# Two-layer graph transformer: in the second layer the scores of two heads are issued together at every second step

### What does this kernel compute?

```python
def reference(x, adj, ...):                     # x (8, 1024, 384), adj (8, 1024, 1024), float32
    x = _layernorm(x + _L0_gnn_ref(x, adj, ...))     # 8 heads of 48, scores + adj, softmax, wo, rmsnorm, FFN 1536
    x = _layernorm(x + _L1_gnn_ref(x, adj, ...))     # the layer that the change touches
    return x

def _L1_gnn_ref(g, adj, Wq, bq, Wk, bk, Wv, bv, beta):        # H = 12 heads, HD = 32
    ...
    scores = jnp.einsum('bhqd,bhkd->bhqk', q, k) / jnp.sqrt(HD)
    scores = scores + beta * adj[:, None]
    scores = jnp.where(adj[:, None] > 0, scores, -9e15)
    probs = jax.nn.softmax(scores, axis=-1)
    return jnp.einsum('bhqk,bhkd->bhqd', probs, v)...
```

### What does the change do?

In the second layer, at even `s` (so at odd `i`), TensorE issues the scores of `s` and `s + 1`, four matmuls, into the four banks; at odd `s` it issues none. Both transposes of a pair of steps and the half product with V follow one another. The wait ahead of a pair is for the sum of `s - 1` in place of `s - 2`. The late V projections of the second layer are all issued at `i = -3`, once per pass. VectorE, ScalarE and GpSimd keep their programs.

```diff
-PE_LATE = ({-3: (0, 1), -1: (2, 3)}, {-3: (1,), -2: (2, 3)})
+PE_LATE = ({-3: (0, 1), -1: (2, 3)}, {-3: (1, 2, 3)})
...
-                        if l == 1 and s < n:
+                        if l == 1 and s < n and s % 2 == 0:
                             t, h = s // HEADS[l], s % HEADS[l]
                             if s >= 2:
-                                pe.wait_ge(sum_ready, b * NSTEP + STEP0[l] + s - 1)
+                                pe.wait_ge(sum_ready, b * NSTEP + STEP0[l] + s)
...
-                            for c in range(NC):
-                                sl = slice(c * CH, (c + 1) * CH)
-                                mm = pe.matmul(ps[:, 2 * (s % 2) + c, :], stack(0, h)[:, t * P:(t + 1) * P],
-                                               stack(1, h)[:, sl], start=True, stop=True)
-                            mm.then_inc(scores_ready, 1)
+                            for j in range(2):
+                                for c in range(NC):
+                                    sl = slice(c * CH, (c + 1) * CH)
+                                    mm = pe.matmul(ps[:, 2 * j + c, :], stack(0, h + j)[:, t * P:(t + 1) * P],
+                                                   stack(1, h + j)[:, sl], start=True, stop=True)
+                                mm.then_inc(scores_ready, 1)
```

### What does the profiler show before the change?

The page is one execution under the profiler, slowest core; times in us unless marked ns, Lnnn a source line. Parts: engine busy times, 40 slices in busy tenths (PEclk is TensorE's granted clock), DMA queues, the critical chain, the costliest instruction groups (busy, mean ns, idle before and its releaser), DMA issues.

```text
span 4896.1 us, 123624 instructions
## 1 busy us (share of the span) xinstructions
PE 4594.5 (94%) x44044; PEld 3926.1 (80%) x44044; DVE 3034.3 (62%) x5730; ACT 3026.1 (62%) x5863; POOL 1245.9 (25%) x1439
## 2 busy tenths in 40 slices
PE   2999999989999899999999999999999999999998
PEld 2888878878788787887878878788787887878877
DVE  2554866548664585645856468564685646856477
ACT  2653966539675495744957459573595736946378
POOL 1022420234202341034410334103431034301342
PEclk9999999999999999999999999999999999999999
DMA  8222131231402314023140231402414114142131
GB/s 295 59 116 75 55 100 31 115 93 37 108 28 110 97 40 105 23 110 97 41 103 23 110 99 42 106 19 110 105 36 107 63 65 113 33 105 93 40 105 57
DMA packets 138825, 400.02 MB, mean 82 GB/s; under 512 B 27904, under 2 KB 51072, under 8 KB 134656
## 3 DMA queue, kind: packets, MB, share of 16 engines
q1 hardware_dynamic: 116784, 338.70, 22.0%
q0 software_dynamic: 21456, 53.52, 4.7%
HBM read 236.01 MB, written 30.28 MB: 54 GB/s over the span
## 4 chain that ended last, share of the span: by engine, by line
issue 46%; PE 33%; POOL 8%; DMA 6%; SPq 5%; DVE 1%; ACT 1%; POOLq 0%; DVEq 0%; ACTq 0%
PE ps L1083 14%; PE ps L1066 8%; PE ps L1119 8%; SPq L376 4%; DMA arena<-stg 4%; POOL stat L457 2%; POOL O L699 1%; POOL X L695 1%; POOL O L683 1%; POOL stat L455 1%; DMA wv<-split_v 1%; PE ps L980 1%; PE ps L981 1%; PE ps L982 1%; DVE stg L499 1%
## 5 line engine op out<-in xcount | busy, mean ns | idle before, releaser
L931 DVE CUSTOM_DVE_ANT_0 T<-ps,A 128x1024 f32<-128x1024 f32 x1184 | 1446.3, 1223 | 652.1 <-PE ps L1052 482.2
L824 ACT ACTIVATE T<-T,nmax 128x1024 f32<-128x1024 f32 x1264 | 1470.0, 1163 | 23.0 <-DVE nmax L931 23.0
L1083 PE MATMUL ps<-ident,T 128*128 128x128 f32 x10112 | 1313.5, 274 | 2.0
L1083 PEld LDWEIGHTS ps<-ident,T 128*128 128x128 f32 x10112 | 1151.1, 140 | 201.0 <-issue 104.3
L812 ACT COPY PT<-ps 128x512 f32<-128x512 f32 x1280 | 747.7, 584 | 522.4 <-PE ps L1083 521.3
L1119 PE MATMUL ps<-PT,V 128*48 128x128 f32 (+1 forms) x20480 | 913.7, 275 | 5.2
L1119 PEld LDWEIGHTS ps<-PT,V 128*48 128x48 f32 (+1 forms) x20480 | 752.2, 115 | 116.3 <-issue 83.6
L1066 PE MATMUL ps<-arena 96*128 96x512 f32 x1536 | 555.4, 444 | 46.1 <-DVE O L499 23.9
L945 DVE COPY PT<-ps 128x512 f32<-128x512 f32 x768 | 526.7, 686 | 30.2 <-PE ps L1083 30.2
L1052 PE MATMUL ps<-arena 48*128 48x512 f32 x3072 | 427.1, 410 | 29.9 <-DMA arena<-stg 29.8
L528 DVE TENSOR_TENSOR hT<-V,hT 128x512 fp32r<-128x512 f32 x192 | 146.5, 766 | 494.3 <-ACT hT L855 494.3
(11 more groups left out here) (101 smaller groups left out, 6910.5 us busy)
## 6 DMA issues: line engine op xcount, KB each, us to landing
arena<-split_ff SPq DMA_DIRECT2D x96, 768.0 KB, 15.3
A<-in_adj SPq DMA_DIRECT2D x120, 512.0 KB, 3.6
wqk<-split_qk SPq DMA_DIRECT2D x100, 384.0 KB, 5.4
arena<-stg SPq DMA_DIRECT2D x200, 128.0 KB, 5.4
wv<-split_v SPq DMA_DIRECT2D x17, 1152.0 KB, 9.0
arena<-stg SPq DMA_DIRECT2D x304, 64.0 KB, 2.8
arena<-stg POOLq DMA_DIRECT2D x120, 128.0 KB, 5.0
X<-in_x SPq DMA_DIRECT2D x72, 192.0 KB, 4.1
```

Source lines behind the costliest of these rows:

```text
L824: nc.scalar.activation(t_slot(l, s), t_slot(l, s), ACT.Exp, bias=nmax[:, t, h:h + 1], scale=-1.0, accum_out=rsum[:, t, h:h + 1]).then_inc( ...
L931: nc.vector.tensor_tensor_reduce(t_slot(l, s).rearrange("p (a n) -> p a n", a=2), ps[:, 2 * (s % 2):2 * (s % 2) + 2, :], adj_rows(l, t).re ...
L1083: mm = pe.transpose(ps[:, t_bank(i, part), k * P:(k + 1) * P], t_slot(l, i)[:, kk * P:(kk + 1) * P], ident[:])
```

### How long did it take before?

| | before |
|---|---|
| median of 3 runs | 4903.62 us (4896.0 to 4911.52) |
| the profiled execution | 4901.31 us, span 4896.1 us |
| TensorE matmul / weight load | 4594.5 us (94%) / 3926.1 us (80%) |
| VectorE / ScalarE | 3034.3 us (62%) / 3026.1 us (62%) |
| scores of the second layer (L1066) | 1536 matmuls, 555.4 us busy |

### What was expected?

TensorE was taken to set the pace in the second layer's attention. Four gains and two losses of 0.10 us in six pairs leave 0.033 us a pair, 13 us in 384 pairs: 4891 us, range 4860 to 4923 us.

### What happened to the run time?

New time over old: 1.010, so slower.

The changed kernel takes 4955.59 us (median of 4, 4941.82 to 4965.24) against 4907.49 us beside it: ratio 1.010, 95% interval 1.0069 to 1.013. Timed a second time it took 4952.19 us against 4911.61 us: 1.009, 1.0073 to 1.0107. It is slower by 41 to 48 us, above the range of the prediction.

A forecast was written before the change was run, and what follows sets the result against it.

The forecast's parts named there:

- The saving of 0.10 us a pair: Second layer's attention on TensorE: second scores cost 0.45 us instead of 0.55 with one switch fewer; at most about 38 us.
- The loss in two pairs of six: Second layer's attention, pairs where VectorE also copies the odd step's second bank: length kept, some 0.10 us more lost waiting.
- The strongest way to the other side: Second layer's attention: loop of scores, sum, sum, scores adds 0.10 us to every pair, 4942 us; slower by over 0.3%: 0.23.

### Why was the prediction wrong?

The prediction was 4891 us; the kernel took 4955.59 us. **The main cause: a switch from transposes to scores costs TensorE next to nothing (0.01 us at most), so there was nothing to gain, while the scores of two heads must wait for two sums. That leaves TensorE idle where each graph's second layer starts (21 us over eight graphs in the traces, part of it at the lower clock), and the chain through both sums makes the largest part of the 18 us that the later steps lost.**

**The saving of 0.10 us a pair was the term that failed; it is zero.** The prediction took pairs of steps, 384 in all, gave four of six a gain of 0.10 us each, since one of two switches from transposes to scores goes, and charged the other two 0.10 us for a tighter wait. For the gain it read the cost of a pair's second scores, 0.55 us, from their start to that of the transposes, and took 0.10 us of it for the switch. The timeline of the kernel before around it, matmuls and weight loads:

```profile
1135.68 0.30 PEld L1066 LDWEIGHTS ps<-arena 96*128 96x128 f32 x2
1135.70 0.71 PE L1066 MATMUL ps<-arena 96*128 96x512 f32 x2
1136.02 0.37 PEld L1083 LDWEIGHTS ps<-ident,T 128*128 128x128 f32 x2
1136.25 0.27 PE L1083 MATMUL ps<-ident,T 128*128 128x128 f32 x1
```

The last transpose starts at 1135.676 in the trace, and the first score 0.028 us behind it, where transposes otherwise follow one another by 0.109 us. The score's record begins 0.08 us early, and so the first score seems to take 0.314 us instead of 0.233. The two cancel: 0.342 us either way. The load of the transposes starts at 1136.02, as the second score starts, and is done before that matmul is. By the Trainium skill, page "TensorE: Matmul & The Clock Gate", section "Architectural detail: the array is 16× 32×32, not 1× 128×128", TensorE's queue can pull weight loads ahead of matmuls in flight; the trace agrees: the load starts while the second score is in flight, and the transposes start 0.23 us behind it, the distance at which scores follow one another. The kernel before with each step's second score moved between the two halves of the transposes, so with twice as many switches, shows that a switch is free: 2.90 us from a pair's first score to its product with V with three switches back to scores, 2.90 us in the changed kernel with none. So the credit of four pairs in six falls from 0.10 us to nothing, and with it 26 us of the sum (256 pairs).

**The loss in two pairs of six was right, and nearly right in size.** They are the pairs in which VectorE also copies the second bank of the odd step. They went from 4.12 to 4.20 us; the prediction said 0.10 us. The chain is the one it named: scores, first sum, VectorE's copy, second sum, next scores. From step 8 to 84 it makes 7.6 of the 12.2 us that the trace lost. With that copy moved to ScalarE in the changed kernel these pairs took 4.01 us, the whole kernel 37.0 us less, and in the kernel before the same move took 20.3 us off, so that the gap between the two fell from 40.6 to 23.9 us (in the second layer's attention, by the traces, from 39.5 to 26.9 us).

**The other pairs lost 0.01 to 0.02 us each**: three in six went from 3.89 to 3.91 us, the fourth from 4.00 to 4.01 us. It fits the trace that the thirteenth of sixteen transposes, the first into the bank that ScalarE's copy has to leave, has its weights loaded 0.07 us late, since no scores stand between the two steps any more; the transpose behind it starts 0.02 us late. This wait was not isolated by a run.

**The start of each graph was not in the sum at all.** The prediction took one steady pair and multiplied it by 384. From the first scores to those of step 8 the eight graphs went from 140.1 to 161.4 us. There TensorE stands still 1.64 to 1.75 us ahead of the scores of step 4, for the most part until the second sum is done and with no product with V to do meanwhile; before it was 0.50 to 0.61 us. With the wait ahead of step 6 that is 13 us more idle time over the eight starts. With the start alone put back the kernel took 17.7 us more than before and the starts fell to 144.2 us; with the start alone changed it took 11.7 us more, and the trace of every later step was as before. By these timings the start costs less than the 21 us of the traces.

Part of the start's cost is the clock: in the second graph the mean granted clock over the stretch went from 0.89 to 0.78. In both kernels TensorE stands idle 6 to 7 us ahead of its first scores there, the granted clock falls to its lower level meanwhile, and the projections behind the scores start 0.32 us apart at the lower level (1.2 GHz) and 0.17 us at the upper (2.4 GHz). In the changed kernel the clock falls again behind the idle 1.75 us; it does so in three of the eight starts, and in the other five it doesn't. Over the eight starts the time at the lower level went from 36.9 to 49.9 us; half of the 13 us more, about 6.5 of the 21 us, is my estimate of what that costs, from the two distances of the projections. By the same page of the Trainium skill, section "What's actually happening", the default of the clock is the lower level and activity lifts it; the rows agree, since in this graph's start the first fall comes within an idle stretch, the second right behind one, and the clock rises while TensorE works. In two traces of the changed kernel the starts with a second fall took 21.3 to 21.5 us and those without one 19.0 to 20.2 us, against 16.9 to 18.0 us before.

**The strongest way to the other side was named but with the wrong reach.** The prediction gave 4942 us for a loop of scores, sum, sum and scores that adds 0.10 us to every pair. The loop does set the pace, in two pairs of six and at the starts, not in every pair; without the credit that was enough. That the kernel came out near this figure (4952 and 4956 us) is a coincidence of the sum: it counted every pair and no start.

**What stays open.** The traces place 39 us in the second layer's attention, 3.7 us of it behind the last pair of scores of the graphs, without a known cause; the timings give 41 and 48 us. The two halves of the change timed apart make 29.4 us, some 10 us less, which the intervals of the timings don't exclude. Executions of one and the same program spread as far: the kernel before took 4897.7 us at a mean granted clock of 0.987 and 4927.07 us at 0.979, and the profiled execution of before (0.987) is among its fastest. The rest of the first profiled difference, 16 us outside the second layer's attention, lies for the most part between the first layer's scores and the second layer's (45 us at the lower clock in the profiled execution of before, 76 us in that of after). That time is no mark of the change: over the eight traces it lies between 45 and 82 us, and the 82 us are those of the kernel before with the copies moved, which has no pairs in the second layer.

### What carries over to other kernels?

Before paying a wait to save a switch between two kinds of matmul, compare whole stretches by their starts: from the first matmul of the group to the start of work that stands behind it in both kernels, in a stretch that no wait touches. A batch of two that needs all buffers turns "wait for the one before last" into "wait for the last"; look at what that does where the pipeline fills, not only in a steady step, and multiply the fill by the times that it happens.

### What did the runs show of the hardware?

Alternating 512-column and 128-column float32 matmuls at every half step costs TensorE no more than 0.01 us a switch: 2.90 us with three switches back, 2.88 us with one and 2.90 us with none, for the same four scores and sixteen transposes. And one program's time goes by and large with its mean granted clock: 29 us between an execution at 0.987 and one at 0.979, over half of the effect that was studied here, though two executions at 0.985 lie 17 us apart.
